# Input laid out set by set, group norm on the raw image, results in one transfer per row: a convolutional attention block on 8 cores

**Profile.** One profiled execution on the slowest core, in us unless ns is written; L12 is line 12 of the kernel. 1 busy time (PEld: TensorE's weight loads), 2 busy tenths in 40 slices (PEclk: granted clock), 3 DMA queues, 4 the chain that ended last, 5 costly groups with the idle time before them and its releaser, 6 DMA issues.

```text
span 1935.1 us, 16396 instructions; the slowest of 8 cores (1899.3 to 1935.1 us)
## 1 busy us (share of the span) xinstructions
PE 1433.9 (74%) x5602; PEld 708.4 (37%) x5602; DVE 1573.6 (81%) x1143; ACT 1068.8 (55%) x2313; POOL 160.2 (8%) x177
## 2 busy tenths in 40 slices
PE   0003789898889989888999988887558586867676
PEld 0002235354444544444454444443223232322332
DVE  6775689999999999999988999996798656857750
ACT  0002567778767867776776777866455334334321
POOL 0000001000000000000000000000002111112111
PEclk9999999999999999999788999998878888878888
DMA  9996645436454543644553564347698999999998
GB/s 306 334 332 162 150 106 136 93 87 141 110 103 93 132 97 82 147 109 86 111 117 79 110 131 98 79 108 183 150 251 215 250 260 255 272 257 274 274 258 223
DMA packets 178786, 327.00 MB, mean 169 GB/s; under 512 B 10352, under 2 KB 151472, under 8 KB 167440
## 3 DMA queue, kind: packets, MB, share of 16 engines
q1 hardware_dynamic: 131904, 196.72, 36.0%
q0 software_dynamic: 30672, 104.08, 28.6%
q10 hardware_dynamic: 16128, 25.17, 4.1%
HBM read 183.32 MB, written 50.34 MB: 121 GB/s over the span
## 4 chain that ended last, share of the span: by engine, by line
PE 30%; DMA 29%; ACT 22%; DVE 9%; issue 5%; SPq 4%; ACTq 0%; POOL 0%; POOLq 0%; DVEq 0%
DMA v_rows<-conv_mem 12%; PE psum L488 9%; PE psum L511 9%; DMA result<-second_mem 7%; DVE conv_mem L1037 7%; DMA u_mem<-x_k 6%; PE psum L493 5%; ACT ao_main L732 5%; ACT u_mem L688 5%; ACT second_mem L763 5%; PE psum L541 4%; ACT qk_mem L711 3%; SPq L343 2%; ACT ao_rest L732 2%; ACT result L745 2%
## 5 line engine op out<-in xcount | busy, mean ns | idle before, releaser
L1037 DVE SCALAR_TENSOR_TENSOR conv_mem<-u_mem,taps,conv_mem 128x1024 f32<-128x1024 f32 (+1 forms) x782 | 1248.8, 1672 | 9.6 <-ACT u_mem L688 8.8
L488 PE MATMUL psum<-x_ring,w_main 128*128 128x512 f32 (+1 forms) x1104 | 440.2, 647 | 165.4 <-ACT u_mem L688 147.5
L688 ACT ACTIVATE u_mem<-psum,u_bias 128x512 f32<-128x512 f32 x382 | 241.4, 686 | 248.7 <-PE psum L493 245.8
L488 PEld LDWEIGHTS psum<-x_ring,w_main 128*128 128x128 f32 (+1 forms) x1104 | 138.7, 172 | 353.4 <-issue 158.8
L493 PE MATMUL psum<-x_ring,w_rest 64*128 64x512 f32 (+1 forms) x1104 | 246.6, 661 | 0.0
L511 PE MATMUL psum<-u_mem,pair_diag 128*128 128x512 f32 x384 | 185.7, 637 | 33.3 <-ACT qk_mem L711 33.3
L541 PE MATMUL psum<-qk_mem 128*96 128x192 f32 x1024 | 187.9, 346 | 23.0 <-ACT qk_mem L711 23.0
L763 ACT ACTIVATE second_mem<-u_mem,taps 128x1024 f32<-128x1024 f32 (+1 forms) x114 | 168.4, 1508 | 42.3 <-DMA result<-second_mem 42.3
L541 PEld LDWEIGHTS psum<-qk_mem 128*96 128x96 f32 x1024 | 174.5, 174 | 43.1 <-ACT qk_mem L711 26.9
L732 ACT ACTIVATE ao_main<-conv_mem 128x256 f32<-128x256 f32 x448 | 181.4, 426 | 0.2
L533 PEld LDWEIGHTS psum<-ident,conv_mem 128*128 128x128 f32 x1152 | 126.2, 143 | 130.4 <-issue 100.2
(11 more groups left out here) (102 smaller groups left out, 953.4 us busy)
## 6 DMA issues: line engine op xcount, KB each, us to landing
u_mem<-x_k SPq DMA_DIRECT2D x23, 2048.0 KB, 20.0
x_ring<-x_k SPq DMA_DIRECT2D x34, 1024.0 KB, 7.0
result<-second_mem POOLq DMA_DIRECT2D x34, 1024.0 KB, 7.5
x_ring<-x_v SPq DMA_DIRECT2D x18, 1024.0 KB, 13.8
x_ring<-x_k SPq DMA_DIRECT2D x68, 256.0 KB, 7.9
result<-second_mem POOLq DMA_DIRECT2D x34, 512.0 KB, 4.9
logits_mem<-second_mem POOLq DMA_DIRECT2D x32, 512.0 KB, 7.5
v_rows<-conv_mem SPq DMA_DIRECT2D x16, 1024.0 KB, 16.3
```

The costliest lines, as they stand in the source:

```text
L488: pe.matmul(to, w_main[:, col:col + width], x_ring[:, x_set % 2, s:s + 3:2, :], start=True, stop=False)
L688: ins = act.activation(rows, bank, ACT.Identity, bias=u_bias[:, i:i + 1])
L1037: dve.scalar_tensor_tensor(acc, u[m][:, (g + dy) % 4, :, dx:dx + W], taps[:, i, k:k + 1], before, ALU.mult, ALU.add).then_inc(taps_done[m], 1)
```

**Old kernel.**

- time, median of 3 runs: 1925.45 us (1919.34 to 1928.62)
- span of the profiled execution, slowest core (a run besides the three; its own time is not recorded apart from the span): 1935.1 us
- spans of the 8 cores in it: 1899.3 to 1935.1 us
- median of die 0, die 1: 1924.2 us at clock 0.919, 1917.4 us at clock 0.921
- busy PE, DVE, ACT, POOL: 1433.9 us (74%), 1573.6 us (81%), 1068.8 us (55%), 160.2 us (8%)
- moved by transfers: 327.00 MB in 178,786 packets, of which 151,472 under 2 KB
- queue q1 (SyncE), q0 (GpSimd, accumulates), q10 (ScalarE): share of 16 engines: 36.0%, 28.6%, 4.1%
- chain that ended last: PE 30%, DMA 29%, ACT 22%, DVE 9%, issue 5%, SPq 4%

**Reference program.**

```python
# x: (2, 192, 256, 256) float32; qkv_w (576, 192), dw_w (576, 1, 3, 3), proj_w (192, 192), 8 heads
def reference(x, qkv_w, dw_w, proj_w, temperature):
    n = group_norm(x, G=32)                                   # no weights
    qkv = einsum('oc,bchw->bohw', qkv_w, n)                   # 1x1 convolution
    qkv = depthwise_conv_3x3(qkv, dw_w, padding='SAME')
    q, k, v = split(qkv, 3, axis=1)                           # each reshaped to (b, 8, 192, h*w / 8)
    q, k = l2norm(q), l2norm(k)
    attn = softmax(einsum('bhcn,bhdn->bhcd', q, k) * temperature)
    out = einsum('bhcd,bhdn->bhcn', attn, v).reshape(b, c, h, w)
    return x + einsum('oc,bchw->bohw', proj_w, out)
```

**Patch.** The host lays the input out as the ring holds it: `x_k` and `x_v` become (partition, set, 12 slots, 256), so that a set is one transfer of 128 rows of 12 KB, where it was three transfers of 1 KB rows. The group norm reads the image itself (`x_img`, a new input), 384 rows in each partition, in the same 23 and 3 pieces of up to 16 KB per partition. The result leaves as (partition, row, 6 slots, 256) in one transfer of 6 KB rows instead of three of 1 KB rows, and the host puts it in place. The accumulate that adds the input is two transfers of 4 KB and 2 KB rows instead of three of 1 KB rows. Arithmetic on the engines, sizes of the tiles and order of the issues are as before.

```diff
-GN_PARTS = [(m, r, GN_ROWS) for m in range(PER_PARTITION) for r in range(0, ROWS1, GN_ROWS)][:-1] + [
-    (PER_PARTITION - 1, ROWS1 - 16, 8), (PER_PARTITION - 1, ROWS1 - 8, 4), (PER_PARTITION - 1, ROWS1 - 4, 4)]
+GN_PARTS = [(r, GN_ROWS) for r in range(0, GN_PER_PARTITION, GN_ROWS)][:-1] + [
+    (GN_PER_PARTITION - 16, 8), (GN_PER_PARTITION - 8, 4), (GN_PER_PARTITION - 4, 4)]
+X_SLOTS, OUT_SLOTS = CHUNKS + CHUNKS // 2, OWN + OWN // 2
...
-            x_gn = x_k.rearrange("c s r w -> (c s) r w").rearrange("(p m) r w -> p m r w", p=P)
+            x_gn = x_img.rearrange("c h w -> (c h) w").rearrange("(p r) w -> p r w", p=P)
...
-                sp.dma_start(gn_in[k % GN_RING][:, 0:n * W], x_gn[:, m, 1 + r:1 + r + n, :]).then_inc(gn_loaded[k % GN_RING], DMA)
+                r, n = GN_PARTS[k]
+                sp.dma_start(gn_in[k % GN_RING][:, 0:n * W], x_gn[:, r:r + n, :]).then_inc(gn_loaded[k % GN_RING], DMA)
...
                 source, t = (x_k, g) if g < SETS1 else (x_v, g - SETS1)
-                sp.dma_start(x_ring[:, g % 2, 0:CHUNKS, :], source[0:P, :, t, :]).then_inc(x_loaded[g % 2], DMA)
-                rest = source[P:C].rearrange("c (s e) r w -> c e s r w", e=2)
-                for half in range(2):
-                    sp.dma_start(x_ring[REST * half:REST * (half + 1), g % 2, CHUNKS:, :], rest[:, half, :, t, :]).then_inc(
-                        x_loaded[g % 2], DMA)
+                sp.dma_start(x_ring[:, g % 2, :, :], source[:, t, :, :]).then_inc(x_loaded[g % 2], DMA)
...
             def store_out(r):
...
-                sp.dma_start(out[0:P, :, r, :], result[:, q, 0:OWN, :]).then_inc(out_stored[q], DMA)
-                for half in range(2):
-                    sp.dma_start(out[P:C, half:half + 3:2, r, :],
-                                 result[REST * half:REST * (half + 1), q, OWN:, :]).then_inc(out_stored[q], DMA)
+                sp.dma_start(out[:, r], result[:, q]).then_inc(out_stored[q], DMA)
...
             def add_input(r):
...
-                pool.dma_start(result[:, r % 2, 0:OWN, :], x_v[0:P, 0:OWN, 1 + r, :], accum_op=ALU.add).then_inc(input_added[r % 2], DMA)
-                for half in range(2):
-                    pool.dma_start(result[REST * half:REST * (half + 1), r % 2, OWN:, :],
-                                   x_v[P:C, half:half + 3:2, 1 + r, :], accum_op=ALU.add).then_inc(input_added[r % 2], DMA)
+                for to, of in ((slice(0, OWN), slice(0, OWN)), (slice(OWN, OUT_SLOTS), slice(CHUNKS, CHUNKS + OWN // 2))):
+                    pool.dma_start(result[:, r % 2, to, :], x_v[:, 1 + r, of, :], accum_op=ALU.add).then_inc(input_added[r % 2], DMA)
...
+    def by_set(chunks):
+        rows = np.stack(chunks, axis=2)
+        rest = np.concatenate([rows[P:, :, 0::2], rows[P:, :, 1::2]])
+        return np.ascontiguousarray(np.concatenate([rows[:P], rest], axis=2))
...
-    out_dram = nc.dram_tensor("out_dram", (C, OWN, ROWS2, W), F32, kind="ExternalOutput").ap()
+    out_dram = nc.dram_tensor("out_dram", (P, ROWS2, OUT_SLOTS, W), F32, kind="ExternalOutput").ap()
```

More of the change, by code:

```diff
@@ L43 @@
 GN_CHUNK = GN_ROWS * W
-PER_PARTITION = C * CHUNKS // P
-GN_PARTS = [(m, r, GN_ROWS) for m in range(PER_PARTITION) for r in range(0, ROWS1, GN_ROWS)][:-1] + [
-    (PER_PARTITION - 1, ROWS1 - 16, 8), (PER_PARTITION - 1, ROWS1 - 8, 4), (PER_PARTITION - 1, ROWS1 - 4, 4)]
+GN_PER_PARTITION = C * H // P
+GN_PARTS = [(r, GN_ROWS) for r in range(0, GN_PER_PARTITION, GN_ROWS)][:-1] + [
+    (GN_PER_PARTITION - 16, 8), (GN_PER_PARTITION - 8, 4), (GN_PER_PARTITION - 4, 4)]
+X_SLOTS, OUT_SLOTS = CHUNKS + CHUNKS // 2, OWN + OWN // 2
 GN_RING = 4
@@ L137, in fills_ahead, with conv_preact_core @@
     return len(u_schedule()[2][r]) if r == 2 else 2
-def conv_preact_core(nc, x_k, x_v, w_qkv_t, taps_in, proj_t, temperature, ident_in, group_avg_in, group_sel_in,
+def conv_preact_core(nc, x_img, x_k, x_v, w_qkv_t, taps_in, proj_t, temperature, ident_in, group_avg_in, group_sel_in,
                      edge_mask_in, out):
@@ L192, in conv_preact_core @@
         soft = sb("soft", [LQ, 4, HEADS])
-        x_ring = sb("x_ring", [P, 2, CHUNKS + CHUNKS // 2, W])
+        x_ring = sb("x_ring", [P, 2, X_SLOTS, W])
         u_mem = sb("u_mem", [P, sum(U_RING[m] * SLOTS[m] for m in STAGE1) * PAD])
@@ L201, in conv_preact_core @@
         ao_main, ao_rest = sb("ao_main", [P, OWN, W]), sb("ao_rest", [P, OWN, W])
-        result = sb("result", [P, 2, 6, W])
+        result = sb("result", [P, 2, OUT_SLOTS, W])
         second_mem = sb("second_mem", [P, 8, W])
@@ L239, in conv_preact_core @@
         gn_in = [u_mem[:, GN_CHUNK * q:GN_CHUNK * (q + 1)] for q in range(GN_RING)]
-        bn = qk_mem[:, 0:PER_PARTITION * ROWS1 * W // BN * 6].rearrange("p (k s) -> p k s", s=6)
+        bn = qk_mem[:, 0:GN_PER_PARTITION * W // BN * 6].rearrange("p (k s) -> p k s", s=6)
         k_scale = u_mem[0:LQ, u_start["q_rest"]:u_start["q_rest"] + HEADS * LK].rearrange("p (h n) -> p h n", h=HEADS)
@@ L301, in _ @@
         def _(sp):
-            x_gn = x_k.rearrange("c s r w -> (c s) r w").rearrange("(p m) r w -> p m r w", p=P)
+            x_gn = x_img.rearrange("c h w -> (c h) w").rearrange("(p r) w -> p r w", p=P)
             def gn_load(k):
-                m, r, n = GN_PARTS[k]
-                sp.dma_start(gn_in[k % GN_RING][:, 0:n * W], x_gn[:, m, 1 + r:1 + r + n, :]).then_inc(gn_loaded[k % GN_RING], DMA)
+                r, n = GN_PARTS[k]
+                sp.dma_start(gn_in[k % GN_RING][:, 0:n * W], x_gn[:, r:r + n, :]).then_inc(gn_loaded[k % GN_RING], DMA)
             def load_set(g):
@@ L337, in store_out @@
                 if r < ROWS2 - 1:
-                    sp.wait_ge(input_added[q], 3 * DMA * (r // 2 + 1))
+                    sp.wait_ge(input_added[q], 2 * DMA * (r // 2 + 1))
                 else:
                     sp.wait_ge(out_evac, 3 * (r + 1))
-                sp.dma_start(out[0:P, :, r, :], result[:, q, 0:OWN, :]).then_inc(out_stored[q], DMA)
-                for half in range(2):
-                    sp.dma_start(out[P:C, half:half + 3:2, r, :],
-                                 result[REST * half:REST * (half + 1), q, OWN:, :]).then_inc(out_stored[q], DMA)
+                sp.dma_start(out[:, r], result[:, q]).then_inc(out_stored[q], DMA)
             def store_v0(r):
@@ L407, in _ @@
             for q in range(2):
-                sp.wait_ge(out_stored[q], 3 * DMA * ROWS2 // 2)
+                sp.wait_ge(out_stored[q], DMA * ROWS2 // 2)
         @block.gpsimd
@@ L475, in first_conv @@
                             seen.add(g)
-                            pe.wait_ge(x_loaded[g % 2], 3 * DMA * (g // 2 + 1))
+                            pe.wait_ge(x_loaded[g % 2], DMA * (g // 2 + 1))
                         if f >= 2:
@@ L894, in take_out @@
                 if r >= 2:
-                    act.wait_ge(out_stored[r % 2], 3 * DMA * (r // 2))
+                    act.wait_ge(out_stored[r % 2], DMA * (r // 2))
                 else:
@@ L955, in _ @@
             at = 0
-            for k, (_, _, n) in enumerate(GN_PARTS):
+            for k, (_, n) in enumerate(GN_PARTS):
                 dve.wait_ge(gn_loaded[k % GN_RING], DMA * (k // GN_RING + 1))
@@ L1152 @@
             order = chunk_order(chunk_group)
-            x_k = np.stack([padded[b, :, ROWS1 * s:ROWS1 * s + SETS1] for s in order], axis=1)
+            x_k = by_set([padded[b, :, ROWS1 * s:ROWS1 * s + SETS1] for s in order])
             for row_group in range(ROW_GROUPS):
                 r0 = ROWS2 * row_group
-                x_v = np.stack([padded[b, :, ROWS1 * s + r0:ROWS1 * s + r0 + SETS2] for s in order], axis=1)
-                in_maps.append({"x_k": x_k, "x_v": x_v, **shared, "edge_mask_in": edge_masks(order, row_group)})
+                x_v = by_set([padded[b, :, ROWS1 * s + r0:ROWS1 * s + r0 + SETS2] for s in order])
+                in_maps.append({"x_img": x[b], "x_k": x_k, "x_v": x_v, **shared, "edge_mask_in": edge_masks(order, row_group)})
                 places.append((b, order[:OWN], r0))
@@ L1165 @@
     for (b, own, r0), result in zip(places, results):
+        got = result["out_dram"]
         for i, s in enumerate(own):
-            out[b, :, ROWS1 * s + r0:ROWS1 * s + r0 + ROWS2, :] = result["out_dram"][:, i]
+            rows = slice(ROWS1 * s + r0, ROWS1 * s + r0 + ROWS2)
+            out[b, 0:P, rows, :] = got[:, :, i]
+            out[b, P:C, rows, :] = got[REST * (i % 2):REST * (i % 2 + 1), :, OWN + i // 2]
     return out
```

**After the run.** Change in run time: -1.6%.

| | before | after |
|---|---|---|
| time, median | 1926.36 us | 1897.76 us |
| ratio, with 95% interval | | 0.9838 (0.9812 to 0.9863) |
| span of the profiled execution, slowest core | 1935.1 us | 1886.8 us |
| mean of the 8 cores' spans (before: the runs beside the first four experiments) | 1909.4 us | 1877.1 us |
| packets (327 MB in both) | 178,786 | 85,233 |

The change is faster by 1.6%, about 31 us. In some executions the cores of one die show a lower clock and take some per cent longer; the ratios and the means of the cores leave these out.

A forecast was written before the change was run, and what follows sets the result against it. It took transfers to bound the group norm and the end, and VectorE with ScalarE and accumulate links the middle. 29 us saved less 8 lost gave 21 us: 1904 us, range 1868 to 1932.

The forecast's parts named there:

- The last stage: From 1400 us, transfer engines full: 34.6 MB of input sets and results in longer rows were to save 29 us.
- Its price per KB: Last stage: 62 ns per KB for 1 KB rows against 48 for 16 KB rows, a saving of 13.4 ns per KB.
- The accumulates of the middle stage: 160 to 1400 us: 16 accumulates on the chain meeting 12 KB-row loads were to lose 0.5 us each, 8 us.
- 29 - 8: Whole kernel: 29 us saved at the end less 8 us lost in the middle stretch, 21 us saved.
- The way to a slower end: Middle stretch: accumulates wait out the whole load, 4 us more 16 times, 65 us; about 1960 us, slower given 0.18.
- The group norm: First 150 us, waiting for transfers: rows are 16 KB before and after, so no gain was counted.
- The input's accumulate: Residual's accumulates get longer rows, but their queue pays 85 ns per KB in long rows already, so nothing was counted.
- SyncE's issuing: End's chain: one result-store issue for three shortens SyncE's issuing (11.04 us at one time), but most becomes waiting elsewhere.

The follow-up runs named there:

- the first four experiments: Against the kernel before: change with 1 KB rows, one issue (0.9993); change with three issues (0.9875); new result store alone (0.9935); change without its result store (0.9903).

**Why the prediction was right, and where its sum was not.**

The main cause of the 31 us: the input loads and the result stores go from 1 KB rows to 12 and 6 KB rows, and cost the transfer engines less time per KB (of 1000 B): 48.7 ns instead of 57.8 in the last stage's queue of loads and stores, 43.3 instead of 59.3 in the middle stage's loads. Two runs show it, by the mean of the cores' spans (1909.4 us before, 1877.1 with the change). With the change whole but 1 KB rows put back by gaps in DRAM, still in one issue each, it is 1905.6 us. With the long rows in three issues again instead of one, it is 1880.6 us. So the rows are worth about 28.5 of 32.3 us and one issue for three about 3.7. The run with gaps had a lower mean clock (0.913 against 0.922 before). Read off at one clock, an estimate from the spans and clocks of all runs, the rows are worth 23 to 27 of 35 us and the issues 7 to 12. By the same estimate for each stage in the profiles, the last stage gains 21 us, where the transfer engines are full, and the middle stage about 10, where they are half idle.

- **The last stage, forecast 29 us.** The term was right in kind and somewhat too large: 26 us between the two profiles (499.6 to 473.6 us from the first product with the attention matrix to the end), 21 at one clock. The forecast gave the results 12.6 of 34.6 MB, 36%. The new result store alone saved 11.6 us and everything else without it 19.2, so 38%. That closeness is luck: each saving is known to some 7 us, and at one clock the two are 12 and 28.
- **Its price per KB.** It was taken from the middle stage's 1 KB loads (62 ns) and the group norm's 16 KB rows (48 ns), a difference of 13.4. In the last stage the queue of loads and stores went from 57.8 to 48.7 ns per KB, by 9.1, stores and intermediates that did not change among them. Nor is the price set by the length of the rows alone: 1 KB rows in one issue paid 55.0 there, and rows of 2 to 8 KB in three issues 51.2. The Trainium skill, "DMA: Bandwidth & Descriptors", section Specifications, gives 512 B as the least transfer for line rate. The trace does not agree for this kernel: in the middle stage, loads in one issue each paid 54.0 ns per KB in rows of 1 KB and 43.3 in rows of 12 KB.
- **The accumulates of the middle stage, forecast to cost 8 us.** This term failed: it has the wrong sign. The prediction took it that a load in 12 KB rows would crowd the accumulate that meets it on the chain. That accumulate takes 7.91 us where it took 8.25, and the median of all 1 MB accumulates falls from 7.5 to 7.0 us. The load is cheaper for the engines (762 us for 17.52 MB in 400 us, where it was 1069 for 17.30). That brought time: over the kernel before, the change and six variants of them, the middle stage, at one clock, takes 1258 to 1262 us where the loads pay 59 to 61 ns per KB, 1254 where they pay 52 to 54, and 1249 to 1250 where they pay 43 to 45, with accumulates of 7.5, 7.25 to 7.35 and 7.0 us. So 29 - 8 should have been about 21 + 10. The end was put too high and the middle too low, and that the two errors partly cancel is luck.
- **The way to a slower end** (accumulates that wait out the whole load, 65 us) needs the same crowding and did not come.
- **The group norm, forecast nothing.** The two profiles show 160.2 and 156.2 us. A kernel with the old group norm and the old input layout took 156.8, so the 4 us are put down to the execution and not to the raw image.
- **The input's accumulate, forecast nothing.** Right in time, wrong in its reason: the accumulate queue does pay for 1 KB rows (86.4 against 82.0 ns per KB), but with them back the mean of the cores was 1867.3 us. Price times bytes over 16 engines gave 8 us for it that never showed. Why not stays open: the chain of the kernel after holds accumulates of the input (3% of it, 29.22 us at one time), so the end does wait for some.
- **SyncE's issuing, forecast to turn into waits elsewhere.** So it did in the main. Issuing fell from 304 to 329 us of 350 to 101 to 118, a loss of 200 us of work on an engine that stood in the chain, and the chain went on through ScalarE's store of the attended rows, 27.43 us at one time. With the new result store alone SyncE still issued for 274 to 318 us and the kernel was 11.6 us faster; with 1 KB rows in one issue it issued for only 191 to 226 and the kernel was 3.8 us faster. How long SyncE is held does not account for most of the saving.

What stays open: a row's cost has two faces, the engines' time and the hold-up of SyncE behind many rows, and no run took one away with the other kept. That the second alone is worth little is argued from the two runs just named. Open too is why some of these kernels ran at a lower clock, and so whether one issue for three is worth 4 us or 12.

**What to carry to other kernels.**

Where the transfer engines are full, count the bytes that move in short rows: the queue of loads and stores paid 57.8 ns per KB here with 1 KB rows and 48.7 with 12 and 6 KB rows, and laying data out on the host in the order of the tile turned that into 21 to 26 us. Where the engines are half idle (share 0.50 in the middle stage), look for a transfer on the chain that meets the loads: here accumulates fell from 7.5 to 7.0 us and the stage gained about 10 us. Compare stages at one clock: 0.01 of mean granted clock was worth 6 us of the middle stage, more than half of that gain, and the whole times alone hid it. A long issue on the queue's engine went with short rows here; longer rows cured it, and fewer issues with short rows gained little (3.8 us as measured).

**What the hardware showed that was not expected.**

The length of an issue says little of the transfer issued; by these rows, it goes with what was issued ahead of it. The same two transfers of a folded half (256 KB each, 1 KB rows) took 1.32 to 2.91 us to issue in the middle stage (core 0, 600 to 800 us), 12.41 us in the last, and 21.20 us once the store beside them had become cheap; with 4 KB rows they took 1.13 us. With one issue of short rows the load itself was issued in 0.65 us, and the stores behind it were held instead:

```profile
1482.32 0.65 SPq L314 DMA_DIRECT2D x_ring<-x_v  x1
1504.69 6.47 SPq L365 DMA_DIRECT2D u_mem<-v_rows  x2
1511.21 12.49 SPq L339 DMA_DIRECT2D out_dram<-result  x1
1523.75 6.11 SPq L343 DMA_DIRECT2D v_rows<-conv_mem  x1
```

This is SyncE's timeline on core 0 of the kernel with 1 KB rows in one issue each: 12.49 us for a single result store. With long rows the same store took 2.00 us in the row shown above, though up to 9.03 us in others.
